# Attention's output projection one row later, its input transpose two rows ahead, and VectorE's warp work spread over the steps

**Profiler page.** The page is one execution under the profiler, slowest core; times in us unless marked ns, Lnnn a source line. Parts: engine busy times, 40 slices in busy tenths (PEclk is TensorE's granted clock), DMA queues, the critical chain, the costliest instruction groups (busy, mean ns, idle before and its releaser), DMA issues.

```text
span 17287.0 us, 295298 instructions
## 1 busy us (share of the span) xinstructions
PE 13901.4 (80%) x88040; PEld 11880.8 (69%) x89128; DVE 11777.7 (68%) x27890; ACT 10100.9 (58%) x15115; POOL 6476.8 (37%) x6527
## 2 busy tenths in 40 slices
PE   5777775779999999999677777746983999999998
PEld 3555554768887888888555555546872778778777
DVE  5444446567888888888844444454772888888888
ACT  2333331167788778777533333301772888887887
POOL 0000000045666666666400000000566666666666
PEclk8888886578899889888888888855886899998998
DMA  2000004622222222222300000055221222222222
GB/s 100 25 25 25 25 25 135 171 66 51 53 56 56 52 54 55 54 53 53 111 24 25 25 25 25 25 187 140 50 52 19 54 56 56 56 55 53 57 55 47
DMA packets 2188064, 1010.94 MB, mean 58 GB/s; under 512 B 1337680, under 2 KB 2160976, under 8 KB 2177744
## 3 DMA queue, kind: packets, MB, share of 16 engines
q1 hardware_dynamic: 1843408, 885.60, 18.3%
q0 software_dynamic: 203264, 51.59, 3.0%
q10 hardware_dynamic: 139264, 50.36, 1.1%
HBM read 716.19 MB, written 270.81 MB: 57 GB/s over the span
## 4 chain that ended last, share of the span: by engine, by line
PE 51%; DVE 21%; issue 11%; DMA 8%; ACT 4%; SPq 3%; POOL 2%; DVEq 1%; ACTq 0%; POOLq 0%
PE banks L1381 22%; PE banks L1232 8%; DVE warped L1140 5%; PE banks L1368 5%; DMA space<-in_x 5%; DVE space L1152 4%; PE banks L1281 3%; PE banks L1273 3%; PE banks L1227 3%; PE bank L1311 2%; DVE space L1062 2%; DMA neighbour_table<-entries 2%; SPq L579 2%; PE banks L1217 2%; DMA space<-x_scratch 1%
## 5 line engine op out<-in xcount | busy, mean ns | idle before, releaser
L761 POOL DMA_INDIRECT near<-neighbour_table,idx x6144 | 6226.7, 1013 | 10686.1 <-issue 8876.1
L1381 PEld LDWEIGHTS banks<-space 128*128 128x128 f32 x53248 | 7119.3, 209 | 1398.7 <-issue 927.4
L1381 PE MATMUL banks<-space 128*128 128x80 f32 x53248 | 7044.9, 290 | 675.9 <-DVE space L1152 566.3
L1543 ACT ACTIVATE space<-banks,cell 128x1024 f32<-128x1024 f32 x3328 | 3698.1, 1111 | 1828.4 <-PE banks L1368 1736.3
L1152 DVE TENSOR_TENSOR space<-banks,space 128x640 f32<-128x640 f32 x3328 | 2729.0, 820 | 1910.1 <-PE banks L1381 1834.4
L1552 ACT ACTIVATE space<-space 128x1024 f32<-128x1024 f32 x3328 | 3488.7, 1048 | 0.0
L1140 DVE TENSOR_REDUCE warped<-space 128x32 f32<-128x640 f32 x3328 | 2689.6, 808 | 0.0
L1368 PE MATMUL banks<-parts_of,selector 128*128 128x512 bf16 x5568 | 1911.2, 411 | 261.8 <-issue 200.1
L1232 PE MATMUL banks<-space,win 128*128 128x256 f32 x4096 | 1410.8, 506 | 321.6 <-ACT space L1444 321.6
L1463 ACT ACTIVATE space<-space,nmax 128x160 f32<-128x160 f32 x2048 | 852.5, 420 | 1083.5 <-DVE nmax L868 1070.1
L1232 PEld LDWEIGHTS banks<-space,win 128*128 128x128 f32 x4096 | 1030.0, 259 | 611.6 <-ACT space L1444 421.7
(11 more groups left out here) (190 smaller groups left out, 15936.6 us busy)
## 6 DMA issues: line engine op xcount, KB each, us to landing
space<-window_table SPq DMA_DIRECT2D x3328, 96.0 KB
near<-neighbour_table,idx POOLq DMA_INDIRECT x6144
window_table<-space SPq DMA_DIRECT2D x40, 1664.0 KB, 14.5
space<-in_x SPq DMA_DIRECT2D x32, 2048.0 KB, 7.5
space<-in_x SPq DMA_DIRECT2D x256, 256.0 KB, 2.7
x_scratch<-space SPq DMA_DIRECT2D x256, 256.0 KB, 2.2
space<-x_scratch SPq DMA_DIRECT2D x32, 2048.0 KB, 7.4
space<-x_scratch SPq DMA_DIRECT2D x128, 512.0 KB, 3.5
```

The source lines that it names most:

```text
L761: pool.indirect_dma_start(near[:, k, u, h, :], None, tables[b], bass.IndirectOffsetOnAxis(idx[:, k, u, h:h + 1], 0)).then_inc(gathered[b][ ...
L1381: ins = nc.tensor.matmul(dst[:, u // 2, at:at + QR * CI], hats[:, j, u * P:(u + 1) * P], win_v[:, par, 2 * i + j, row:row + QR * CI], star ...
L1543: nc.scalar.activation(hats_of(par, k, i).rearrange("p j i -> p (j i)"), pair_bank[0][:, :, :].rearrange("p j i -> p (j i)"), ACT.Abs, bia ...
```

**Starting point.**

- Measured time, median of three: 17251.01 us
- Profiled execution, its own time: 17288.81 us
- Span of the profile: 17287.0 us
- TensorE matmul busy: 13901.4 us (80%)
- TensorE weight load busy: 11880.8 us (69%)
- VectorE busy: 11777.7 us (68%)
- ScalarE busy: 10100.9 us (58%)
- GpSimd busy: 6476.8 us (37%)
- Mean granted TensorE clock: 0.831

**Task.**

```python
x = x + attention(group_norm(x))   # per row t: 4 heads, |i - j| <= 16, qkv and output projections, 256 channels
x = x + warp(group_norm(x))        # hmid = relu(conv1x1(u)); flow = conv1x1(hmid); value = conv1x1(u)
                                   # out  = periodic bilinear sample of value at base_grid + flow, 32 heads
```

**Modification.** In attention the output projection of row t moves behind the scores of row t + 1, with the residual addition and the store. The transpose of x and its normalisation are done two rows ahead, in a PSUM bank of their own (bank 6 in place of bank 0), the input plus output bias is kept for two rows, and x is loaded once both its readers are done. ScalarE takes the third head's exponentials before it touches the next row. In the warp the normalisation of the unit after next is divided over the last two steps, the y hats are made in four parts in place of two, the interpolation weights move to step 1 of the following unit, the count of outside positions is taken at a unit's end, and the quotas and the steps of TensorE's small products are set anew. The core of the diff:

```diff
-        HIDDEN_AT, FLOW_AT, TRANSPOSES_AT, TURN_AT, COUNT_AT = 2, 3, 4, 6, STEPS_U - 1
-        RELU_AT, HATS_AT = 3, STEPS_U - 2
-        FINISH_AT = 7
-        PREP_QUOTA = (2, 0, 0, 0, 1, 2, 2, 1, 3, 2, 3, 2, 2) + (0,) * (STEPS_U - 13)
-        COMBINE_QUOTA = (1, 2, 2) + (0,) * (STEPS_U - 3)
+        HIDDEN_AT, FLOW_AT, TRANSPOSES_AT, TURN_AT, COUNT_AT = 0, 1, 3, 4, STEPS_U - 1
+        RELU_AT, FINISH_AT = 1, 6
+        PREP_QUOTA = (0, 0, 1, 1, 2, 2, 1, 2, 1, 1, 2, 2, 3)
+        COMBINE_QUOTA = (3, 2) + (0,) * (STEPS_U - 2)
+        NORM_AT = (STEPS_U - 2, STEPS_U - 1)
...
-        HY_PARTS = ((0, HALF), (HALF, STEPS_U))
+        HY_PARTS = ((0, 3), (3, 6), (6, 9), (9, STEPS_U))
...
+            def load_next(b, t, k):
+
+                sp.wait_ge(x_bo_ready, b * T + t - 1)
+                sp.wait_ge(xt_done, b * T + t - 1)
+                load_x(b, t, k)
+
+            def front(b, pair, k):
+                load_next(b, 2, 0)
+
+            def store_x1(b, t, k):
+                sp.wait_ge(x1_ready, b * T + t + 1)
+                sp.dma_start(x1[b, t].rearrange("(q p) c -> p q c", p=P), x1_out[:, k]).then_inc(x1_stored[k], 16)
+
             def step(b, pair, k, last=False):
                 t = 2 * pair + k
-                sp.wait_ge(x1_ready, b * T + t + 1)
-                sp.dma_start(x1[b, t].rearrange("(q p) c -> p q c", p=P), x1_out[:, k]).then_inc(x1_stored[k], 16)
-
-                if not (isinstance(t, int) and t + 2 >= T):
-                    load_x(b, t + 2, k)
+                if not (isinstance(t, int) and t == 0):
+                    store_x1(b, t - 1, 1 - k)
+                if not (isinstance(t, int) and t + 3 >= T):
+                    load_next(b, t + 3, 1 - k)
+                if last:
+                    store_x1(b, t, k)
...
+            def add_v_bias(b, t, k):
                 dve.wait_ge(v_done, b * T + t + 1)
                 dve.tensor_tensor(v[:, k], bank[1][:, :].rearrange("p (q c) -> p q c", q=NF),
                                   bv_in[:, :].unsqueeze(1).to_broadcast([P, NF, C]), ALU.add
                                   ).then_inc(v_ready, 1)
 
+            def add_out_bias(b, t, pair, k):
+
+                dve.wait_ge(x_loaded[k], 16 * (b * (T // 2) + pair + 1))
+
+                wait(dve, x1_ready, b * T + t - 1)
+                dve.tensor_tensor(x_bo[:, k], x_in[:, k], bo[:, :].unsqueeze(1).to_broadcast([P, NF, C]), ALU.add
+                                  ).then_inc(x_bo_ready, 1)
+
+            def residual(b, t, pair, k):
+
+                n = b * T + t
+                dve.wait_ge(y_done, n + 1)
+                dve.wait_ge(x_bo_ready, n + 1)
+
+                wait(dve, x1_stored[k], 16 * (b * (T // 2) + pair))
+                dve.tensor_tensor(x1_out[:, k], bank[0][:, :].rearrange("p (q c) -> p q c", q=NF), x_bo[:, k],
+                                  ALU.add).then_inc(x1_ready, 1)
+
+            def front(b, pair, k):
+                add_out_bias(b, 0, 0, 0)
+                add_v_bias(b, 0, 0)
+                add_out_bias(b, 1, 0, 1)
+
             def step(b, pair, k, last=False):
-                n = b * T + 2 * pair + k
+                t = 2 * pair + k
+                n = b * T + t
                 ch = Chain(dve, att_chain, n * ATT_LINKS)
+
+                def probability(h):
+                    dve.wait_ge(exp_done, n * HEADS + h + 1)
+                    ch.link(dve.reciprocal(rsum[:, h, :], esum[:, h, :]))
+                    dst = prob[:, h, :].rearrange("p (w k) -> p w k", w=2)[:, :, 0:WIN]
+
+                    dve.tensor_tensor(dst, ex[:, h], rsum[:, h, :].unsqueeze(2).to_broadcast([P, 2, WIN]), ALU.mult
+                                      ).then_inc(prob_ready, 1)
+
                 for h in range(HEADS):
 
                     dve.wait_ge(scores_done, 4 * n + (1, 2, 4, 4)[h])
                     ch.link(ins)
                     dve.tensor_reduce(nmax[:, h, :], sm[:, h], X, ALU.max, negate=True).then_inc(max_ready, 1)
                 for h in range(HEADS):
-                    dve.wait_ge(exp_done, n * HEADS + h + 1)
-                    ch.link(dve.reciprocal(rsum[:, h, :], esum[:, h, :]))
-                    dst = prob[:, h, :].rearrange("p (w k) -> p w k", w=2)[:, :, 0:WIN]
-
-                    dve.tensor_tensor(dst, ex[:, h], rsum[:, h, :].unsqueeze(2).to_broadcast([P, 2, WIN]), ALU.mult
-                                      ).then_inc(prob_ready, 1)
+                    probability(h)
+                first = isinstance(t, int) and t == 0
+                if not first:
+                    residual(b, t - 1, pair - (1 - k), 1 - k)
                 if not last:
-                    front(b, pair + k, 1 - k)
-
-                dve.wait_ge(x_loaded[k], 16 * (b * (T // 2) + pair + 1))
-                ch.link(dve.tensor_tensor(x_bo[:, :, :], x_in[:, k], bo[:, :].unsqueeze(1).to_broadcast([P, NF, C]),
-                                          ALU.add))
+                    add_v_bias(b, t + 1, 1 - k)
+                    if not first:
+                        add_out_bias(b, t + 1, pair + k, 1 - k)
                 for h in (1, 3):
                     dve.wait_ge(pt_done, n * HEADS + h + 1)
                     dve.tensor_copy(pt[:, h].rearrange("p j i -> p (j i)"), bank[3 + h % 3][:, :]
                                     ).then_inc(pt_ready[1], 1)
-                dve.wait_ge(y_done, n + 1)
-
-                wait(dve, x1_stored[k], 16 * (b * (T // 2) + pair))
-                dve.tensor_tensor(x1_out[:, k], bank[0][:, :].rearrange("p (q c) -> p q c", q=NF), x_bo[:, :, :],
-                                  ALU.add).then_inc(x1_ready, 1)
+                if last:
+                    residual(b, t, pair, k)
                 assert ch.n == ATT_LINKS
...
+            def norm(b, pair, par, k):
+
+                m = b * UNITS + 2 * pair + k
+                tx = pair % TX
+                dve.wait_ge(w_loaded[2 * par + k], 16 * (b * (PAIRS // 2) + pair // 2 + 1))
+                mean, rstd = normalised(b, k, tx)
+
+                wait(dve, flow_done, m)
+                dve.tensor_tensor(w_u[:, :, :], w_in[:, 2 * par + k], mean, ALU.subtract).then_inc(w_u_centred, 1)
+                yield
+                dve.wait_ge(w_u_centred, m + 1)
+                dve.tensor_tensor(w_u[:, :, :], w_u[:, :, :], rstd, ALU.mult).then_inc(w_u_ready, 1)
+                yield
+
             def prep(b, pair, par, k):
 
                 c = 2 * pair + k
                 ty, tx = tile_at(pair, k)
                 m = b * UNITS + c
                 ch = Chain(dve, warp_chain, m * PREP_LINKS)
-                dve.wait_ge(w_loaded[2 * par + k], 16 * (b * (PAIRS // 2) + pair // 2 + 1))
-                mean, rstd = normalised(b, k, tx)
-                yield from ch.later(dve.tensor_tensor(w_u[:, :, :], w_in[:, 2 * par + k], mean, ALU.subtract))
-                dve.tensor_tensor(w_u[:, :, :], w_u[:, :, :], rstd, ALU.mult).then_inc(w_u_ready, 1)
...
                 y_diff(0)
+                yield
+                y_diff(1)
                 ch.mark(dve.tensor_tensor(over[:, :, :, :], flo[:, :, :, :], at, ALU.is_gt))
                 ch.mark(dve.scalar_tensor_tensor(far_x[:, :, :], x_at, 0.0, far_y[:, :, :], ALU.is_lt, ALU.max))
                 yield from ch.settle()
-                y_diff(1)
+                y_diff(2)
                 ch.mark(dve.tensor_tensor(flo[:, :, :, :], flo[:, :, :, :], over[:, :, :, :], ALU.subtract))
                 ch.mark(dve.scalar_tensor_tensor(out_f[:, k], x_at, XW - 1.0, far_x[:, :, :], ALU.is_ge, ALU.max))
                 yield from ch.settle()
+                y_diff(3)
...
+            def weights(k):
                 for dy, wy in enumerate((comp, frac)):
                     for dx, wx in enumerate((comp, frac)):
                         dve.tensor_tensor(wts[:, k, :, :, dy, dx], wy[:, :, 0, :], wx[:, :, 1, :], ALU.mult)
...
+                no_more = isinstance(pair, int) and 2 * pair + k + 2 >= UNITS
+                scaled = iter(()) if no_more else norm(b, pair + 1, 1 - par, k)
...
                     if i:
                         add_up(i - 1)
-                    if i == 0:
-                        take_count(m, k)
-                        if k == 0 and not (isinstance(pair, int) and pair + 2 >= PAIRS):
-                            offsets(b, pair + 2, par)
+                    if i == 0 and k == 0 and not (isinstance(pair, int) and pair + 2 >= PAIRS):
+                        offsets(b, pair + 2, par)
+                    if i == 1:
+                        weights(k)
                     for n in range(max(COMBINE_QUOTA[i], PREP_QUOTA[i])):
                         if n < PREP_QUOTA[i]:
                             next(steps, None)
                             next(ends, None)
                     if i == FINISH_AT and not first:
                         finish(b, *prior)
+                    if i in NORM_AT:
+                        next(scaled, None)
+                if not last:
```

(133 more changed lines are left out.)

**Predicted.** The prediction took TensorE's order and waits, with the clock they cost, to bound attention and warp: 17251 - 1350 (attention) - 1020 (warp) is about 14880 us. It predicted 14900 us, between 14400 and 15700.

**After the run.** New time over old: 1.0128, so slower.

The changed kernel took 17484.21 us (median of four runs, 17478.86 to 17495.07), the kernel before, beside it, 17283.45 us. The ratio is 1.0128 with a 95% interval of 1.0069 to 1.0188: 1.3% slower, by 0.7% to 1.9%, where a gain of 14% had been forecast. Almost nothing of the two large changes behind that small number can be seen in it.

The account below looks back on a forecast made before the run.

Parts of the forecast that it names:

- Attention: Attention, 256 rows: projections and an early transpose fill the softmax's time; 15.2 us a row, 5.3 us less, 1350 us in all.
- The 20.73 us that the prediction names: Attention before the change: the spacing at which successive rows start, with TensorE busy about 16 us a row.
- the row's TensorE work: Attention: TensorE's work in a row without the half-clock stretches, put at some 14 us.
- the waits of about 1 us put on top: Attention: a few short waits expected to remain beside TensorE's some 14 us of work, giving 15.2 us a row.
- The warp: Warp, 256 units: levelled VectorE steps end TensorE's waits and slowdowns; 34.4 us a unit, 4 us less, 1020 us in all.
- The rival: Both loops: a new wait holds TensorE at half clock, about 24 us a row, 40 a unit, 18500 us; slower: 0.02.

**Why the prediction was wrong.**

**The main cause.** The change moved the first of ScalarE's absolute values of the y hats from step 11 of a warp unit to step 8, one step after VectorE makes its input. VectorE begins that step 3.3 us, one and a half steps, after TensorE does (6004.01 and 6000.74 us in the unit read). The order is next in ScalarE's queue, and so ScalarE stood still for 3.7 us in each unit with the next x hat behind it. TensorE, which may not overwrite the bank that this hat reads, stood still 3.7 us a unit as well and then ran at 1.2 GHz for some 24 us. The unit went from 38.5 to 46.2 us, 256 x 7.7 = 1970 us, which ate all that attention won. With ScalarE's orders for the y hats moved one or two steps later and nothing else changed, the kernel took 15068.4 us in place of 17484.21.

**Attention: right in mechanism, sized too small.** The forecast was that the projections of two rows and an early transpose would fill the softmax's time, so that a row falls from 20.5 to 15.2 us, because TensorE's waits go and its clock rises with them. The row takes 13.11 us, TensorE is busy 99.6% of the time at a clock of 1.00, and 256 x 7.4 = 1890 us are won, not 1350. (The 20.73 us that the prediction names was read off two rows; over 2000 us they start 20.4 us apart.) Two terms were too high: the row's TensorE work, estimated at 14 us, is 13.1 us, and the waits of about 1 us put on top did not appear. With attention alone changed, the kernel took 15665.85 us, and the kernel before, beside it, 17183.15.

**The warp: the step that failed.** The prediction said: "The change adds no work; it levels VectorE's steps, so that TensorE no longer waits, then slows down." From this it took 4 us off a unit. The first half holds for VectorE, whose busy time is 11841.8 us after 11777.7. The conclusion does not follow from it. It looked at VectorE's quotas alone and left out the third engine between VectorE and TensorE. The diff had the numbers: the quota brings the first y part at VectorE's step 7, and ScalarE asks for it at step 8, before the x hat in the same queue. The margin had been three steps and became one. In place of waits that go, the runs showed a new one of 3.7 us in every unit, a clock of 0.74 in place of 0.88, and 7.7 us more a unit in place of 4 us less.

**The rival was named and had the right form.** The prediction's way to end slower was a new wait in both loops that holds TensorE at half clock. It happened in one of the two, at 46 us a unit where 40 us had been put in; attention won its part all the same. A chance of 0.02 for slower was far too low for a change that reorders three engines against each other in the same step.

**The clock and not the pause made the price.** This is an estimate from the trace. A step's window and x product take 2.17 us at full clock (6002.91 - 6000.74), 13 of them 28 us, and the small products bring the unit to some 31 us. To that come 3.6 us of pause and about 12 us for the 24 us at half clock (52% of a unit, by the mean clock of 0.74): some 46 to 47 us, where 46.2 were measured. When the pause was filled with products that nobody reads, ScalarE still waited 3.7 us a unit, but TensorE kept its clock at 0.98, the unit took 38.0 us and the kernel 15314.54 us, 2170 us less than without that useless work.

The Trainium skill, in "TensorE: Matmul & The Clock Gate", section "HAM oscillation — how this bites in real kernels", describes a loop in which TensorE's wait for a transfer between groups of matmuls lowers its clock, so that each next group starts slow, and advises to arrange the loop so that TensorE stays warm. The trace agrees, with a wait for ScalarE in place of a transfer: the same window product took 1.91 us ahead of the pause and 3.0 to 3.5 us behind it, in every unit between 4000 and 7000 us.

**What stays open.** With the pause removed a unit takes 37.0 us, where 34.4 us had been forecast. The trace shows TensorE waiting 2.3 us in most units for the count of outside positions, which VectorE now takes at a unit's end, and standing still some 3 us once in a loop iteration of four units, with 6 to 11 us behind it until a window product takes less than 2 us again. By an estimate these make up some 3.5 us a unit; taking them away was not tried. The 200 us lost are accounted for: from the first unit's end to the last in each batch the warp took 2064 us longer, and from the first row to the last attention took 1866 us less, which leaves 198 us; the two profiled executions differ by 196 us.

**What to carry to other kernels.**

When work is moved between steps, count for each engine how many steps lie between an input's making and its use, and do it for the engine in the middle too: an order that waits holds back everything behind it in its queue, including what the bottleneck needs. Levelling one engine is worth only what the tightest of these margins leaves. Price a pause of TensorE by what runs behind it at half clock and not by its own length; here a pause of 3.6 us was followed by some 24 us at half clock, 12 us more than the same work takes at full clock. That price is not fixed: with ScalarE's orders moved later, pauses of 3.0 to 3.6 us at another step were followed by full clock again within 6 to 11 us.

**What the runs showed of the hardware that was not expected.**

After each pause of some 3.6 us TensorE stayed at half clock for some 24 us, although it had work nearly all of that time. In every unit between 4000 and 7000 us the window products up to the next unit's step 0 took 3.0 to 3.5 us, and the first one that took 1.91 us again began 2 to 7 us after the hidden layer's product at that step. In the kernel with ScalarE's orders moved later, the 20 pauses of 3.0 to 3.6 us fell one window ahead of that product, and within 6 to 11 us a window product was under 2 us again. What it is in the work there that brings the clock back is not shown.

Nor was a pause of that length needed. In the kernel with attention alone changed TensorE had no pause longer than 2.2 us between 4000 and 7000 us, and the clock was 0.85. The window product behind this pause of 1.38 us took 3.51 us, where the one ahead of it had taken 1.91:

```profile
4552.16 3.51 PE L1446 MATMUL banks<-space 128*128 128x80 f32 x16 [1.38 <-DVE space L1192]
```

Useless products in the pause made the kernel faster by 2170 us. And a busy share says little of speed: TensorE was 91% busy in the warp of the changed kernel at 46.2 us a unit, and 91% busy at 37.0 us a unit once the pause was gone.
